# A gated recurrence with a residual: an earlier second group, later candidate weights, a first chunk for two pairs, and low parts made by an accumulating transfer

**Profile.** How to read it: one execution, slowest core, us unless ns; L and a number is a source line. 1 busy time by engine, 2 the same in 40 slices (tenths; PEclk the granted TensorE clock), 3 DMA queues, 4 the chain that set the end, 5 groups by cost and what they waited for, 6 DMA issues and landing times.

```text
span 155.4 us, 1873 instructions; the slowest of 8 cores (151.9 to 155.4 us)
## 1 busy us (share of the span) xinstructions
PE 140.4 (90%) x600; PEld 112.5 (72%) x600; DVE 122.7 (79%) x95; ACT 81.9 (53%) x91; POOL 25.3 (16%) x35
## 2 busy tenths in 40 slices
PE   7999999719999999999999999999999999999400
PEld 2488888517888888888888888888888888888300
DVE  0347752499883698998898989989999999997980
ACT  3356896994856958699939796985200000000000
POOL 7000010004102000602000604206020202222200
PEclk9999999965999999999999999999999999999955
DMA  4999992009875479693910543606508562999894
GB/s 119 202 241 336 356 296 91 2 0 400 177 105 53 87 202 283 113 154 65 118 22 0 57 79 17 119 0 55 87 2 109 52 113 17 137 121 124 149 118 154
DMA packets 5626, 19.16 MB, mean 123 GB/s; under 512 B 912, under 2 KB 912, under 8 KB 5136
## 3 DMA queue, kind: packets, MB, share of 16 engines
q0 software_dynamic: 2016, 7.40, 35.8%
q1 hardware_dynamic: 3600, 11.64, 28.2%
HBM read 11.11 MB, written 11.62 MB: 146 GB/s over the span
## 4 chain that ended last, share of the span: by engine, by line
PE 72%; DMA 13%; DVE 6%; issue 3%; ACT 2%; SPq 2%; DVEq 0%; ACTq 0%
PE logits L551 24%; PE logits L552 24%; PE logits L553 24%; DMA x_tile<-x_dram 13%; DVE state L447 2%; DVE x_low L354 1%; DVE state L432 1%; SPq L179 1%; SPq L187 1%; DVE weight L384 1%; ACT total L296 1%; ACT total L298 1%; DVE state L455 0%; DVE x_low L347 0%; ACT x_high L270 0%
## 5 line engine op out<-in xcount | busy, mean ns | idle before, releaser
L551 PE MATMUL logits<-x_high,wg_high 128*128 128x512 f32 x112 | 44.7, 399 | 4.1 <-DVE x_low L354 4.1
L552 PE MATMUL logits<-x_low,wg_high 128*128 128x512 f32 x112 | 44.5, 397 | 0.0
L553 PE MATMUL logits<-x_high,wg_low 128*128 128x512 f32 x112 | 44.3, 396 | 0.0
L551 PEld LDWEIGHTS logits<-x_high,wg_high 128*128 128x128 f32 x112 | 21.6, 193 | 9.0 <-issue 4.5
L553 PEld LDWEIGHTS logits<-x_high,wg_low 128*128 128x128 f32 x112 | 21.6, 193 | 4.6
L551 PE MATMUL logits<-x_high,wc_high 128*128 128x512 f32 x64 | 24.9, 389 | 0.0
L552 PE MATMUL logits<-x_low,wc_high 128*128 128x512 f32 x64 | 24.9, 389 | 0.0
L553 PE MATMUL logits<-x_high,wc_low 128*128 128x512 f32 x64 | 24.9, 389 | 0.0
L552 PEld LDWEIGHTS logits<-x_low,wg_high 128*128 128x128 f32 x112 | 21.6, 193 | 4.5
L392 DVE TENSOR_TENSOR_SCAN state<-retain,start_at 128x1032 f32<-128x1032 f32 x8 | 18.4, 2304 | 2.9 <-ACT retain L306 2.9
L402 DVE TENSOR_TENSOR_SCAN total<-retain,ones_at 128x1032 f32<-128x1032 f32 x8 | 18.4, 2298 | 0.0
(11 more groups left out here) (40 smaller groups left out, 151.3 us busy)
## 6 DMA issues: line engine op xcount, KB each, us to landing
out_dram<-state POOLq DMA_DIRECT2D x14, 516.0 KB, 6.7
x_tile<-x_dram SPq DMA_DIRECT2D x3, 1032.0 KB, 7.3
out_dram<-x_dram SPq DMA_DIRECT2D x3, 1032.0 KB, 13.6
weight<-w_gates_dram SPq DMA_DIRECT2D x8, 256.0 KB, 7.4
x_tile<-x_dram SPq DMA_DIRECT2D x4, 258.0 KB, 6.8
weight<-w_cand_dram SPq DMA_DIRECT2D x4, 256.0 KB, 7.9
out_dram<-x_dram SPq DMA_DIRECT2D x1, 516.0 KB, 15.9
out_dram<-state SPq DMA_DIRECT2D x2, 258.0 KB, 4.8
```

Of the source, the lines that this page charges most:

```text
L551: nc.tensor.matmul(bank[:, :], high, xh, start=c == 0, stop=False)
L552: nc.tensor.matmul(bank[:, :], high, xl, start=False, stop=False)
L553: done = nc.tensor.matmul(bank[:, :], low, xh, start=False, stop=c == KC - 1)
```

**Old kernel.**

| | before |
|---|---|
| time, median of 3 runs | 157.03 us (157.03 to 157.34) |
| profiled execution: its time / span of its slowest core (core 4) | 156.9 / 155.4 us |
| TensorE matmul busy | 140.4 us (90%), 600 instructions |
| VectorE busy | 122.7 us (79%) |
| ScalarE busy | 81.9 us (53%) |
| VectorE busy from 104 to 150 us | 43.67 us of 46 |
| TensorE's longest wait once x has come | 4.1 us, ended by VectorE's x_low of the second group (L354) |
| ScalarE's copy that splits a group (L274) | 1.91 us |
| VectorE's subtraction for a group (L354) | 2.28 us |
| load of a group of x (1,032 KB) from issue to landing, median of 3 | 7.3 us |
| queue of GpSimd's accumulating transfers | 7.40 MB, 35.8% of the span on 16 engines |

**Task.**

```python
f = sigmoid(einsum('bsd,hd->bsh', x, W_f) + b_f)
i = sigmoid(einsum('bsd,hd->bsh', x, W_i) + b_i)
total = f + i + EPS
fn, inn = f / total, i / total
new_info = inn * (einsum('bsd,hd->bsh', x, W_h) + b_h)
lc = cumsum(log(fn + EPS), axis=1)
padded = concatenate([zeros, lc], axis=1)
scaling = exp(lc[:, -1:, :] - padded[:, :-1, :])
hidden = cumsum(scaling * new_info, axis=1) + exp(lc) * cond[:, None, :]
out = x + hidden
```

**Change tried.**

- The first four weight chunks and the four chunks of x used to be loaded in turns, then the rest. Now the first weight chunk of the second pair comes right behind the first of the first pair, and TensorE does the first chunk for 8 tiles (two pairs) instead of 4. There are 12 warm-up matmuls instead of 24.
- The load of the second group of x is issued before the candidate weights. ScalarE and VectorE split the second group before the first gates. The candidate weights are split later, inside the loop over pairs (k = 1 and 3).
- For the third and fourth group ScalarE writes the negative of the high part to `x_low`, and an accumulating transfer of GpSimd's queue, inside SBUF, adds `x_tile` to it; VectorE's subtraction for these groups is gone. ScalarE's copy for these groups moves one pair earlier (k = 0 and 2). The load of the fourth group waits for the third group's transfer.
- x is loaded without the pad column (a second input with the pads serves the copy to the output), so the splits read and write flat rows.
- The candidates' results take four buffers (two of `state`, two of `retain`) instead of three, and the clearing of pads goes.

```diff
-WARM_UPS = 24
+
+CAND_SLOT = 6
+WARM_UPS = 12
...
-        def info_slot(k):
-            return (2, 3, 0)[k % 3]
-
         def info_of(k):
-            return state[:, info_slot(k), :, :]
+
+            return (state[:, 2, :, :], state[:, 3, :, :], retain[:, 0, :, :], retain[:, 1, :, :])[k % 4]
...
+        SPLITS = [0, KC] + list(range(1, KC)) + list(range(KC + 1, W_CHUNKS))
+
+        def w_split(n):
+
+            return SPLITS.index(n) + 1
...
             for c in range(KC):
                 sp.dma_start(x_tile[:, c, :], x[0, :, c, :]).then_inc(first_x_loaded[c], 16)
                 load_w(c)
-            load_w(KC)
+                if c == 0:
+                    load_w(KC)
+            for n in range(KC + 1, 2 * KC):
+                load_w(n)
             sp.dma_start(bias[:, :, :], bias_in).then_inc(bias_loaded, 16)
-            for n in range(KC + 1, W_CHUNKS):
-                load_w(n)
-            sp.dma_start(cond[:, :, :], cond_in).then_inc(cond_loaded, 16)
             for g in range(1, GROUPS):
 
                 sp.wait_ge(x_high_ready, x_split(g - 1))
-                sp.wait_ge(x_low_ready, x_split(g - 1))
+                if g <= 2:
+                    sp.wait_ge(x_low_ready, x_split(g - 1))
+                else:
+                    sp.wait_ge(x_low_added[g - 1], 16)
                 sp.dma_start(x_tile[:, :, :], x[g]).then_inc(x_loaded[g], 16)
+                if g == 1:
+                    sp.dma_start(cond[:, :, :], cond_in).then_inc(cond_loaded, 16)
+                    for n in range(2 * KC, W_CHUNKS):
+                        load_w(n)
                 begin_out(g - 1)
...
+            def add_low(g):
+                pool.wait_ge(x_loaded[g], 16)
+                pool.wait_ge(x_less_high, g - 1)
+                pool.dma_start(
+                    x_low.bitcast(F32)[:, g, :, :], x_tile[:, :, :], accum_op=ALU.add
+                ).then_inc(x_low_added[g], 16)
...
             for k in range(PAIRS):
                 pad_start(k)
+                if k in (1, 3):
+                    add_low((k + 3) // 2)
                 if k < last:
                     add_base(k)
-
-            pool.wait_ge(base_added[last - 1], 16)
-            nc.gpsimd.memset(pads(state[:, info_slot(2), :, :]), 0.0).then_inc(pads_cleared, 1)
...
             def split_group(g):
                 act.wait_ge(x_loaded[g], 16)
-                nc.scalar.copy(
-                    plain(x_high[:, g, :, :]), padded(x_tile[:, :, :])
-                ).then_inc(x_high_ready, 1)
+                nc.scalar.copy(flat(x_high[:, g, :, :]), flat(x_tile[:, :, :])).then_inc(x_high_ready, 1)
+                if g >= 2:
+
+                    act.wait_ge(x_high_ready, x_split(g))
+                    nc.scalar.activation(
+                        flat(x_low[:, g, :, :]), flat(x_high.bitcast(F32)[:, g, :, :]), ACT.Copy, scale=-1.0
+                    ).then_inc(x_less_high, 1)
...
             for c in range(KC):
                 split_high(c)
                 weights_high(c)
-            for n in range(KC, W_CHUNKS):
+                if c == 0:
+                    weights_high(KC)
+            for n in range(KC + 1, 2 * KC):
                 weights_high(n)
+            split_group(1)
             act.wait_ge(bias_loaded, 16)
             act.wait_ge(consts_ready, 8)
             gates(0, 0)
             gates(0, 1)
             load_log()
-            split_group(1)
             recip(0)
             for k in range(PAIRS - 1):
                 load_sigmoid()
                 if k + 1 == RAW_SLOT:
 
+                    act.wait_ge(w_low_ready, 2 * KC)
+                if k + 1 == CAND_SLOT:
                     act.wait_ge(w_low_ready, W_CHUNKS)
                 gates(k + 1, 0)
                 retained(k)
                 gates(k + 1, 1)
                 load_log()
+                recip(k + 1)
+                if k in (0, 2):
+                    split_group((k + 4) // 2)
                 if k in (1, 3):
-                    split_group((k + 3) // 2)
-                recip(k + 1)
+                    weights_high(2 * KC + k - 1)
+                    weights_high(2 * KC + k)
...
             for c in range(KC):
                 first_low(c)
                 weights_low(c)
-            for n in range(KC, W_CHUNKS):
+                if c == 0:
+                    weights_low(KC)
+            for n in range(KC + 1, 2 * KC):
                 weights_low(n)
+            group_low(1)
             dve.wait_ge(consts_ready, 8)
             dve.wait_ge(bias_loaded, 16)
             sum_gates(0)
             for k in range(PAIRS - 1):
                 norm_forget(k)
                 norm_input(k)
-                if k == 0:
-                    group_low(1)
                 decay_base(k)
                 sum_gates(k + 1)
-                if k in (1, 3):
-                    group_low((k + 3) // 2)
                 decay_left(k)
                 weigh(k)
+                if k in (1, 3):
+                    weights_low(2 * KC + k - 1)
+                    weights_low(2 * KC + k)
...
-                if k >= 3:
-
-                    dve.wait_ge(info_added[k - 3], 16)
-                elif k == 2:
-                    dve.wait_ge(pads_cleared, 1)
+                if k >= 4:
+
+                    dve.wait_ge(info_added[k - 4], 16)
+                elif k >= 2:
+
+                    dve.wait_ge(decay_ready, PAIRS)
+                    dve.wait_ge(left_ready, PAIRS)
...
+            def first_part(tiles, c, low_w, low_x):
+                for u, kind in tiles:
+                    high, low = weights_of(u, kind, c)
+                    done = nc.tensor.matmul(
+                        bank_of(u, kind)[:, :], low if low_w else high, (x_low if low_x else x_high)[:, 0, c, :],
+                        start=c == 0 and not (low_w or low_x), stop=c == KC - 1 and low_w,
+                    )
+                    if c == KC - 1 and low_w:
+                        done.then_inc(logits_ready, 1)
+
             def first_gates():
-                tiles = order[:4]
+
                 for c in range(KC):
+                    parts = [(order[0:4], w_split(c))]
+                    if c == 0:
+                        parts.append((order[4:8], w_split(KC)))
                     pe.wait_ge(x_high_ready, c + 1)
-                    pe.wait_ge(w_high_ready, c + 1)
-                    for u, kind in tiles:
-                        high, _ = weights_of(u, kind, c)
-                        nc.tensor.matmul(
-                            bank_of(u, kind)[:, :], high, x_high[:, 0, c, :], start=c == 0, stop=False
-                        )
-                    pe.wait_ge(x_low_ready, c + 1)
-                    for u, kind in tiles:
-                        high, _ = weights_of(u, kind, c)
-                        nc.tensor.matmul(
-                            bank_of(u, kind)[:, :], high, x_low[:, 0, c, :], start=False, stop=False
-                        )
-                    pe.wait_ge(w_low_ready, c + 1)
-                    for u, kind in tiles:
-                        _, low = weights_of(u, kind, c)
-                        done = nc.tensor.matmul(
-                            bank_of(u, kind)[:, :], low, x_high[:, 0, c, :], start=False, stop=c == KC - 1
-                        )
-                        if c == KC - 1:
-                            done.then_inc(logits_ready, 1)
-
-            def project(u, kind):
+                    for tiles, split in parts:
+                        pe.wait_ge(w_high_ready, split)
+                        first_part(tiles, c, low_w=False, low_x=False)
+                        pe.wait_ge(x_low_ready, c + 1)
+                        first_part(tiles, c, low_w=False, low_x=True)
+                    for tiles, split in parts:
+                        pe.wait_ge(w_low_ready, split)
+                        first_part(tiles, c, low_w=True, low_x=False)
+
+            def project(u, kind, begin=0):
                 g = u // HC
                 bank = bank_of(u, kind)
-                for c in range(KC):
+                for c in range(begin, KC):
                     high, low = weights_of(u, kind, c)
                     xh, xl = x_high[:, g, c, :], x_low[:, g, c, :]
                     nc.tensor.matmul(bank[:, :], high, xh, start=c == 0, stop=False)
...
                 if u == 0 and kind == CAND:
                     pe.wait_ge(w_low_ready, W_CHUNKS)
                 if u >= HC and u % HC == 0 and kind == FORGET:
-                    pe.wait_ge(x_low_ready, x_split(u // HC))
-                project(u, kind)
+                    g = u // HC
+                    if g == 1:
+                        pe.wait_ge(x_low_ready, x_split(g))
+                    else:
+                        pe.wait_ge(x_low_added[g], 16)
+                project(u, kind, begin=1 if n < 8 else 0)
```

(39 more changed lines are left out.)

**Effect.** New time over old: 1.0066, so slower.

| | before | after |
|---|---|---|
| time, median of 5 runs | 157.03 us (157.02 to 157.34) | 158.28 us (157.85 to 161.72) |
| profiled execution: its time / span of its slowest core | 156.9 / 155.4 us (core 4) | 157.97 / 156.4 us (core 1) |
| TensorE's wait for the second group's low part | 2.2 to 5.0 us by core | none |
| first split of x on ScalarE begins at, by core | 3.9 to 5.3 us | 7.6 to 8.8 us |
| VectorE's first normalization begins at, by core (mean) | 28.6 to 30.5 us (29.4) | 30.5 to 32.4 us (31.5) |

The changed kernel takes 1.0066 times the kernel before (95% interval 1.0049 to 1.0083): it is slower, by 0.7%. In some executions, the one of 161.72 us among them, a part of the cores was granted a lower mean TensorE clock (0.81 to 0.89) than the rest; the ratio leaves such executions out, and the two experiments that met it are read only on cores that were granted 0.96 or more.

A forecast was written before the change was run, and what follows sets the result against it. The prediction took TensorE to bound the kernel: 157.0 - 7.9 (stop, slow matmuls, start) + 3.9 (third group's stop 2.7, lower clock 1.2) = 153.0 us. It named 153.2 us, range 149.5 to 158.0.

The forecast's parts named there:

- TensorE bounds the kernel: Whole kernel: after its first real matmul at 8.01 us TensorE stops only once and runs on to 145.36 us.
- The stop of 4.1 us and the slow matmuls behind it: TensorE's wait for the second group's low part, 4.1 us, then twelve matmuls at 0.43 us, about 2.4 us: both go.
- The start: First weights ready at 5.4 us, warm-ups hold TensorE until 8.01; fewer warm-ups and two pairs on the first chunk gain 1.4 us.
- A stop of 2.7 us for the third group: TensorE wants the third group at about 50.5 us, its transfer lands near 53: 2.7 us lost.
- the 53 of the forecast: Third group's accumulating transfer inside SBUF: estimated at 10 to 11 us after ScalarE's copies, landing near 53 us.
- the forecast's 42.5: Third group on ScalarE: reciprocal ends at 39.8 us, perhaps a microsecond earlier; two copies of 1.9 us end at 42.5.
- For the fourth group, where the forecast added nothing: Load, copies and transfer take about as long as the eight tiles they hide behind: nothing added.
- VectorE loses 4.6 us of subtractions: VectorE, nearly full in the candidate stretch, is freed of 4.6 us of subtractions.
- 5.25 - 12 x 0.23: Twelve slow matmuls after TensorE's stop take 5.25 us instead of 0.23 us each: about 2.4 us to gain.
- the sum of 153.0: Whole kernel: 157.0 us before, less 7.9 of gains, plus 3.9 of losses.

The follow-up runs named there:

- the two experiments that met it: Changed kernel with 24 warm-ups instead of 12: 169.1 us; changed kernel with 64 unused bytes per x row and low parts by VectorE: mean span 150.8 us on six cores.

**Why the forecast was wrong.**

It said 153.2 us, faster; the change made the kernel slower, 158.28 against 157.03 us (1.0066 times). The main cause: VectorE, in its loop with ScalarE, sets the end, not TensorE, so what TensorE gained hardly counted, and the change made VectorE begin later. VectorE's first normalization came 2.0 us later (mean of the cores, 31.5 against 29.4 us), and its path from there to its last instruction became only 1.0 us shorter (120.0 against 121.0). That leaves 1.0 us, and the slowest core's span grew by 1.0 us (155.4 to 156.4).

- **"TensorE bounds the kernel": the step that failed.** It was read from TensorE's busy share of 90% and from a chain of waits that ran through its matmuls. With 64 matmuls (14.5 us) of the candidate tiles left out of the kernel before, the time was the same (1.0004 times, 0.9971 to 1.0037). This shows it for the candidate stretch and the end; in the gate stretch TensorE's stops did reach VectorE, with the small amounts named below. The busy shares alone could not tell: from the first normalization to VectorE's last instruction (121.9 us on core 4 before) TensorE was busy 112.0 us and VectorE 110.6, and VectorE's longest pause was 2.1 us. A warning stood in the Trainium skill, Trainium Kernel Development and Optimization, section Performance Expectations: matmul busy time is a bad measure of how close a kernel is to its roofline, since matmuls are pipelined. This run agrees with the caution: TensorE was busy 90%, and 14.5 us less of its work changed nothing.
- **The stop of 4.1 us and the slow matmuls behind it, 6.5 us of forecast gain: they went, but they had been worth little.** TensorE no longer waits for the second group's low part. VectorE had waited 1.7 to 2.1 us by core, in its second pair, for gates that the stop held up. That is the part which could reach the end, together with 1.2 us for the subtraction that moved out of the first pair.
- **The start, 1.4 us of forecast gain: it became a loss of 2.0 us.** The first chunk of x was split at 7.6 to 8.8 us instead of 3.9 to 5.3. The cause of the late chunk is the pitch of its rows in HBM, 8,192 bytes since the pad column went: with 64 unused bytes behind each partition's row the first chunk was split at 3.9 to 5.4 us again, the first normalization was back at 29.4 us in the mean, and the time was 1.0011 times the kernel before. The Trainium skill, DMA: Bandwidth & Descriptors, section Latency and other measured facts, tells of copies that are slower at row pitches of 2 MiB and more that are powers of two; at 4 MiB, 192 bytes of padding did not help. Here a pitch of 8 KiB slowed the first loads and 64 bytes mended it; the measurement decides, and why the memory does so is not shown.
- **Half the warm-ups**, with the late chunk, left TensorE idle for 3.2 to 4.7 us before its first weights, and the granted clock then stood at the lower level (1.2 GHz): the first 60 matmuls took 16.8 us on the slowest core, 13.6 at the later pace of 0.227 us. With 24 warm-ups, on four cores at a mean granted clock of 0.98 and 0.99, the first normalization came at 28.6 to 31.6 us instead of 31.5 to 32.4. The Trainium skill, TensorE: Matmul & The Clock Gate, section What's actually happening, lists 1.2 and 2.4 GHz as the clock's two states; the trace shows them as matmuls 0.43 and 0.23 us apart.
- **The second group's split ahead of the first gates** ties the first gates to that group's landing: with the early first chunk they began 1.8 us after the start of this split on all eight cores, on one of them at 25.9 us behind a split at 24.1. So even with the pitch mended the slowest core gains less than the mean.
- **A stop of 2.7 us for the third group: it did not come.** The transfer inside SBUF landed at 51.8 to 53.6 us, near the 53 of the forecast, but by two errors that cancel: ScalarE's copies ended 1.3 to 3.2 us later than the forecast's 42.5, and the transfer took 7.3 to 7.4 us and not 10 to 11. TensorE came to the third group at 54.6 to 56.5 us and not at 50.5, so it did not wait. For the fourth group, where the forecast added nothing, the transfer took 7.6 to 11.3 us and TensorE waited 0 to 3.7. On six cores this cost VectorE nothing; on the slowest core VectorE's path was 1.6 us longer than the 119.7 of those six, because it waited for late gates of the last pair and for late candidate tiles.
- **"VectorE loses 4.6 us of subtractions": true, and given back as waits.** ScalarE makes the high copy and the negative copy (1.9 us each) ahead of the next pair's gates, and VectorE's waits for the `retain` that ScalarE makes grew from about 2.9 to 11.6 us. With VectorE subtracting again, and ScalarE making one copy, VectorE's path was 1.3 us shorter (118.4 instead of the 119.7 of the cores where TensorE's stop cost nothing) and the time 1.0005 times the kernel before. The transfer moved work from the engine that sets the end to the engine that it waits for, and lengthened the whole.
- **The later split of the candidate weights, a term that the forecast left out.** Their four low parts had been made before the first normalization; now VectorE makes two of them in its second pair and two in its fourth, 1.2 us each time. With the subtractions back on VectorE the fourth pair has the instructions of before and these two, and took 14.02 us instead of 12.82. That is 2.4 us on VectorE's path, read from its timeline; no run put these splits back.
- **The two losses, the late start and the copies, are separate.** With the pitch mended and the low parts by VectorE together, six cores at a mean granted clock of 0.96 or more had the first normalization at 29.1 instead of 31.2 us, a path of 118.4 instead of 119.7, and a mean span of 150.8 instead of 154.6 us.

Two small slips in the sum changed nothing: 5.25 - 12 x 0.23 is 2.5 and not 2.4, and the 0.2 us between the sum of 153.0 and the 153.2 that was named has no term.

How the 2.0 us at the start divide between the pitch and the warm-ups has no single answer: each edit alone takes back nearly all of it. On the same four cores the first normalization came at 31.9 us in the mean after the change, at 29.7 with 24 warm-ups and the late chunk, and at 29.4 with 12 warm-ups and the early chunk. The loss needs both, since only then did TensorE stand idle for 3.2 to 4.7 us, against 0 to 1.3 with either edit on these four cores; each of these runs is one profiled execution, and they ran on another chip than the changed kernel.

**What to carry to other kernels.**

An engine busy 90% may still have room, and neither its busy share nor a chain of waits through it says so: leave work out of the suspected engine before counting its stops as gain. Work taken from the engine that sets the end is saved only if it does not land in front of what that engine waits for; look at the other engine's order, not at its busy share. Work put off from a time when that engine was idle to a time when it sets the end lengthens the whole, too. A change of layout in HBM is a change of the loads: look at the landing of the first transfer before and after.

**What the runs showed of the hardware.**

Row pitch alone, with the same rows of 2,048 bytes and the same bytes moved, decided when the first chunk landed: 8,192 bytes gave a split at 7.6 to 8.8 us (7.3 to 8.1 on the chip of the second pitch), 8,256 bytes at 3.9 to 5.4. In the first 3.9 us of the span the eight cores moved 20 to 57 GB/s each with the first pitch and 60 to 130 with the second; core 0 moved 52 and then 126. The 40 slices of core 0 with the second pitch:

```profile
GB/s 120 208 232 266 299 411 161 193 277 97 115 139 141 166 430 135 188 107 212 80 84 0 86 54 17 122 0 60 88 0 94 66 122 0 133 121 130 154 121 183
```
